# Scores of 64 queries or keys by 192 columns in six attention layers, and batches that enter each attention stage in pairs

### Which function is being tuned?

```python
x = L0_attn_x                                  # (8, 512, 128)
x = x + 0.5 * ffn0(ln(x))                      # 8 experts, top 1, d_ff 512
x = x + attn0(ln(x))                           # 6 layers, 16 heads of 8, window of 126 keys
x = x + 0.5 * ffn0(ln(x))
x = x + 0.5 * block1(ln(x))                    # causal attention, 16 heads, then 8 experts, top 2
x = x + rec1(ln(x))                            # a recurrence over 512 steps
x = x + 0.5 * block1(ln(x))

# attn0, each layer:
keys = concatenate([past, x], axis=1)          # one key of zeros ahead
scores = einsum('bqhd,bkhd->bhqk', q, k) / sqrt(8)
scores = where((delta >= 0) & (delta <= 125), scores, neg)   # delta: position of the query minus the key's
o = einsum('bhqk,bkhd->bqhd', softmax(scores), v)
x = ln(x + o @ Wo.T + bo); x = ln(x + gelu(x @ W1.T + b1) @ W2.T + b2)
```

### What does the change do?

In the layers each score matmul becomes two, for 64 queries each, into output partitions 0 to 63 and 64 to 127, with the 192 keys that these queries can see in place of 256 (66 and 130 in the first tile); each turned score matmul becomes two, for 64 keys each, with 192 queries for each of the two heads (128 and 64 in the last block). Columns outside are not written. Separately, batches enter the layers and both causal attentions in pairs: the first two are gathered, summed and normalized ahead of the stage, and the others between the stage's own instructions while the batches before them run. Barriers at these places go away, the causal attention's loops are written out, gathered rows go to the place of the expert weights, the weights of the recurrence go to another buffer, and the copy of rows for the transposes of the causal attention is left out.

```diff
                 def score(m, g, v, bank):
                     ...
-                    return pe.matmul(ps[:, bank, s.at(v):s.at(v) + s.kw],
-                                     Q[p][r][rows, v, s.tile * P:(s.tile + 1) * P],
-                                     K[p][r][rows, s.k0:s.k0 + s.kw], start=True, stop=True, skip_group_check=True)
+                    for h in range(2):
+
+                        lo, hi = (0, KPAD + 64 * (h + 1)) if s.padded else (64 * h, 64 * h + 192)
+                        q0 = s.tile * P + 64 * h
+                        m = pe.matmul(ps[64 * h:64 * h + 64, bank, s.at(v) + lo:s.at(v) + hi],
+                                      Q[p][r][rows, v, q0:q0 + 64], K[p][r][rows, s.k0 + lo:s.k0 + hi],
+                                      start=True, stop=True, skip_group_check=True)
+                    return m
                 def turned_score(m, k):
                     ...
-                    pe.matmul(ps[:, bank, 0:2 * t.w].rearrange("p (v q) -> p v q", q=t.w),
-                              K[p][r][rows, t.k0:t.k0 + P], Q[p][r][rows, 0:2, t.q0:t.q0 + t.w],
-                              start=True, stop=True, skip_group_check=True).then_inc(L.a_done, 1)
+                    out = ps[:, bank, 0:2 * t.w].rearrange("p (v q) -> p v q", q=t.w)
+                    for h in range(2):
+
+                        lo, hi = 64 * h, min(64 * h + 192, t.w)
+                        m = pe.matmul(out[64 * h:64 * h + 64, :, lo:hi], K[p][r][rows, t.k0 + lo:t.k0 + lo + 64],
+                                      Q[p][r][rows, 0:2, t.q0 + lo:t.q0 + hi], start=True, stop=True,
+                                      skip_group_check=True)
+                    m.then_inc(L.a_done, 1)
...
                 # GpSimd, ahead of a stage
-                for b in range(5):
+                for b in range(3):
                     gather(b)
-                roots(0)
-                for b in range(5, BATCHES):
-                    gather(b)
-                roots(1)
+                roots(use, 0, 2)
+                gather(3)
...
+            def enter(use, b, r, i):
+
+                if use == 2 or b >= E.PAIRS - 1:
+                    return
+                if (r, i) == (0, 3):
+                    roots(use, 2 * b + 2, 2)
+                if r and i in (0, 2) and b < E.PAIRS - 2:
+                    gather(2 * b + 4 + i // 2)
...
                 # VectorE
-                half = BATCHES // 2
-                for b in range(half + 1):
-                    summed(b)
-                dve.wait_ge(S1.rstd_ready, 2 * use + 1)
-                for b in range(half):
-                    normed(b)
-                for b in range(half + 1, BATCHES):
-                    summed(b)
-                dve.wait_ge(S1.rstd_ready, 2 * use + 2)
-                for b in range(half, BATCHES):
-                    normed(b)
+            def enter_first(use):
+                for b in range(2):
+                    if use < 2:
+                        summed(use, b)
+                for b in range(2):
+                    normed(use, b)
+
+            def enter(use, b, r, i):
+
+                if b < E.PAIRS - 1 and i in (1, 2):
+                    if r:
+                        normed(use, 2 * b + 1 + i)
+                    elif use < 2:
+                        summed(use, 2 * b + 1 + i)
...
             def causal_block(use, ph):
                 if use:
-                    norm_all(X, A)
-                    norm_all(A, H)
-                    for b in range(BATCHES):
-                        affine_by(H, arow, 2)(b, 0)
+                attention(cau, use * BATCHES, use * SHARED_PER_RUN)
                 barrier(dve, ph)
-                attention(cau, use * BATCHES, use * SHARED_PER_RUN, "dve causal")
...
-                run_batches(pe, "pe attention", (), stage)
+                for b in range(BATCHES):
+                    stage(b, b % 2, b == 0, b == BATCHES - 1)
```

More of the change, by code:

```diff
@@ L50 @@
 ROOT_AT = (1, 1)
-PER_TURN = {'dve causal': (26, 2), 'pool causal': (26, 2),
-            'pool moe 1': (26, 2), 'dve moe rows': (16, 2)}
+PER_TURN = {'pool moe 1': (26, 2), 'dve moe rows': (16, 2)}
 class Tally:
@@ L357, in weights_in, with __init__, roots, rows @@
         return 32 * ((SLOTS // self.RING) * use + j // self.RING + 1)
+class Entry:
+    PAIRS = BATCHES // 2
+    def __init__(self, sem):
+        self.var_ready = sem("in_var_ready")
+        self.rstd_ready = sem("in_rstd_ready")
+        self.ready = sem("in_rows_ready")
+    def roots(self, use, b):
+        return self.PAIRS * use + (b // 2 if use < 2 else min(b // 2, 1)) + 1
+    def rows(self, use, b):
+        return BATCHES * use + b + 1
 class RecurrencePhase:
@@ L511, in build @@
         b1s = take(SLOTS, CHUNKS)
-        slot_of, expert_of = take(TILES).bitcast(U32), take(SLOTS).bitcast(I32)
+        expert_of = take(SLOTS).bitcast(I32)
         assert at[0] <= 2 * TILES * P + 2 * 2 * 2 * TOKENS + 2 * 2 * (KPAD + TOKENS)
-        at[0] = 2 * TILES * P + 2 * 2 * 2 * TOKENS + 2 * 2 * (KPAD + TOKENS) + 2 * TPB * HEADS * 32
-        Y = take(TILES, P)
+        Y = w1.rearrange("p e (t k) -> p (e t) k", k=P)
+        slot_of = C[:, 0:TPB, :].rearrange("p a b -> p (a b)").bitcast(U32)
         at[0] = 2 * TILES * P
@@ L559, in build @@
         O4 = take(BATCHES, OUT)
[L560 removed]
+        at[0] = 2 * TILES * P + 2 * 2 * 2 * TOKENS + 2 * 2 * (KPAD + TOKENS) + 2 * TPB * HEADS * 32
         EX = take(BATCHES, TOKENS)
@@ L601, in build @@
         S1 = RoutedPhase(sem)
+        E = Entry(sem)
         R = RecurrencePhase(sem)
@@ L619, in build @@
         PH_MOE1 = 1
-        PH_INIT = 3
-        PH_LAYERS = 4
+        PH_LAYERS = 2
         PH_MOE2 = PH_LAYERS + 1
[L623 to L626, removed]
+        PH_CAUSAL1 = PH_MOE2 + 1
+        PH_REC = PH_CAUSAL1 + 3
+        PH_CAUSAL2 = PH_REC + 2
+        PH_END = PH_CAUSAL2 + 3
         CONSTANTS = 29
@@ L752, in _ @@
             routed_experts(1)
-            barrier(sp, PH_MOE2 + 1)
-            barrier(sp, PH_CAUSAL1)
+            sp.wait_ge(E.var_ready, 2 * BATCHES)
             load_router("L1")
             load_experts("L1")
-            sp.wait_ge(loaded, n[0])
-            barrier(sp, PH_CAUSAL1 + 1)
-            load(aw[:], d["rec_w"])
+            load(pos[:], d["rec_w"])
             load(fw1[:, 0:8], d["rec_f1"])
@@ L766, in _ @@
             sp.wait_ge(loaded, n[0])
-            barrier(sp, PH_CAUSAL1 + 2)
-            barrier(sp, PH_CAUSAL1 + 3)
+            for k in range(3):
+                barrier(sp, PH_CAUSAL1 + k)
             with sp.Fori(0, BATCHES) as b:
@@ L940, in layers, with attention @@
                                 affine(kind, b)
[L942 to L946, removed]
+                            enter(0, s, r, i)
+            def attention(S, u0):
                 def select(b, r, i):
@@ L959, in select @@
                         .then_inc(S.mask_done, 1)
-                def stage(b, p, first=False, last=False):
-                    if not last:
-                        rows(b + 1, 1 - p)
+                for b in range(BATCHES):
                     for r in range(2):
@@ L965, in stage @@
                             select(b, r, i)
-                            if (r, i) == ROOT_AT and not first:
+                            if (r, i) == ROOT_AT and b:
                                 rsqrt(TPB)
-                rows(0, 0)
-                run_batches(pool, name, (chain, norms), stage)
+                            enter(u0 // BATCHES + 1, b, r, i)
                 rsqrt(TPB)
@@ L1016, in routed_experts @@
                                             H[:, t, :], None).then_inc(S1.scattered, 16)
[L1018 to L1034, removed]
+                pool.wait_ge(S1.scattered, 16 * TILES * (use + 1))
@@ L1036, in routed_experts, with gather @@
+                if use == 0:
+                    chain.link(pool.memset(wqks[1], 0.0))
                 pool.wait_ge(S1.y_out, 16 * S1.MOVES * (use + 1))
-                for b in range(5):
+                for b in range(3):
                     gather(b)
-                roots(0)
-                for b in range(5, BATCHES):
-                    gather(b)
-                roots(1)
+                roots(use, 0, 2)
+                gather(3)
+            def gather(b):
+                for t in range(TPB * b, TPB * (b + 1)):
+                    pool.indirect_dma_start(Y[:, t, :], None, ys,
+                                            bass.IndirectOffsetOnAxis(ap=slot_of[:, t:t + 1], axis=0))\
+                        .then_inc(S1.g_in[b], 16)
@@ new lines, in roots @@
+            def roots(use, b, count):
+                n, at = TPB * count, TPB * b
+                once, twice, t = rstd[:, at:at + n], r2[:, at:at + n], nt[:, 0:n]
+                pool.wait_ge(E.var_ready, BATCHES * use + b + count)
+                chain.link(newton_rows(n, at))
+                chain.link(pool.tensor_tensor(t, once, once, ALU.mult))
```

(110 more changed lines are left out.)

34 lines of the change are left out of this document (8 added, 26 removed).

### Where does the old version spend its time?

The page is one execution under the profiler, slowest core; times in us unless marked ns, Lnnn a source line. Parts: engine busy times, 40 slices in busy tenths (PEclk is TensorE's granted clock), DMA queues, the critical chain, the costliest instruction groups (busy, mean ns, idle before and its releaser), DMA issues.

```text
span 5881.5 us, 102363 instructions
## 1 busy us (share of the span) xinstructions
PE 4376.8 (74%) x33740; PEld 2643.4 (45%) x33740; DVE 3417.4 (58%) x15593; ACT 2531.8 (43%) x5084; POOL 1739.8 (30%) x3446
## 2 busy tenths in 40 slices
PE   3589999999999999744899899930000018998999
PEld 3455555555555555434344477610000004444776
DVE  2277777777777777322566312269999975662111
ACT  1256766766676776412355343320000004553333
POOL 3235666666666666523122100000000001221000
PEclk9789999999999999867899799965555558997999
DMA  4400000000000000033100000020000000000000
GB/s 133 119 10 2 5 7 2 10 2 5 7 2 10 2 5 2 1 106 102 30 2 2 3 1 0 0 99 0 0 0 0 0 12 1 2 2 1 1 0 15
DMA packets 118039, 103.12 MB, mean 18 GB/s; under 512 B 20496, under 2 KB 94512, under 8 KB 117168
## 3 DMA queue, kind: packets, MB, share of 16 engines
q1 hardware_dynamic: 113456, 88.61, 5.1%
q0 software_dynamic: 4096, 8.40, 0.5%
HBM read 74.82 MB, written 22.15 MB: 16 GB/s over the span
## 4 chain that ended last, share of the span: by engine, by line
PE 65%; DVE 19%; ACT 7%; issue 4%; POOL 3%; DMA 1%; SPq 0%; DVEq 0%; ACTq 0%; POOLq 0%; PEldq 0%
PE ps L1542 8%; PE ps L1532 8%; PE ps L1220 7%; PE ps L1210 6%; PE ps L1259 5%; PE ps L1416 4%; PE ps L1404 4%; PE ps L1190 3%; PE ps L1200 3%; PE ps L1143 3%; PE ps L1101 3%; DVE arena L2618 3%; DVE arena L2596 3%; ACT arena L1777 3%; PE ps L1445 2%
## 5 line engine op out<-in xcount | busy, mean ns | idle before, releaser
L2097 DVE CUSTOM_DVE_ANT_0 arena<-ps,mask_win 128x256 f32<-128x256 f32 (+1 forms) x3072 | 1011.0, 386 | 321.6 <-PE ps L1210 307.2
L1759 ACT ACTIVATE arena<-ps 128x512 f32<-128x512 f32 (+1 forms) x1536 | 754.3, 544 | 616.2 <-PE ps L1220 614.5
L1220 PE MATMUL ps<-arena 32*128 32x512 f32 (+1 forms) x3072 | 889.0, 589 | 16.1 <-ACT arena L1759 10.1
L1210 PE MATMUL ps<-arena 32*128 32x256 f32 (+1 forms) x6144 | 833.2, 381 | 0.7 <-DVE arena L2097 0.6
L1687 PE MATMUL ps<-arena,ones 128*128 128x342 f32 x16 | 9.0, 738 | 865.8 <-DVE arena L2632 862.4
L1542 PEld LDWEIGHTS ps<-w,arena 128*128 128x128 f32 x4096 | 535.2, 191 | 231.5 <-issue 229.4
L2269 DVE CUSTOM_DVE_ANT_0 arena<-ps,mask_cau 128x512 f32<-128x512 f32 (+3 forms) x1024 | 449.1, 488 | 306.0 <-PE ps L1404 276.4
L1210 PEld LDWEIGHTS ps<-arena 32*128 32x128 f32 x6144 | 494.5, 185 | 256.8 <-DVE arena L2097 78.6
L2316 DVE SCALAR_TENSOR_TENSOR X<-ps,C,X 128x128 f32 (+1 forms) x512 | 144.3, 344 | 773.1 <-PE ps L1542 773.0
L1924 ACT ACTIVATE arena<-ps,eb 128x512 f32<-128x512 f32 x512 | 351.8, 687 | 559.9 <-PE ps L1532 559.9
L901 POOL TENSOR_SCALAR_AFFINE_SELECT arena<-arena 128x1024 f32<-128x1024 f32 x384 | 419.8, 1093 | 476.8 <-ACT arena L1759 467.4
(11 more groups left out here) (317 smaller groups left out, 8051.0 us busy)
## 6 DMA issues: line engine op xcount, KB each, us to landing
w<-in_L_w_dram SPq DMA_DIRECT2D x160, 256.0 KB, 3.1
arena<-xs SPq DMA_DIRECT2D x10, 512.0 KB, 6.2
ys<-arena SPq DMA_DIRECT2D x10, 512.0 KB, 4.8
xs<-zero SPq DMA_DIRECT2D x1, 2560.0 KB, 11.2
w<-in_L_w_dram SPq DMA_DIRECT2D x1, 2048.0 KB
scr_k<-arena SPq DMA_DIRECT2D x8, 256.0 KB, 2.1
scr_v<-arena SPq DMA_DIRECT2D x8, 256.0 KB, 2.3
scr_f<-arena SPq DMA_DIRECT2D x8, 256.0 KB, 2.3
```

Of the source, the lines that this page charges most:

```text
L1210: return pe.matmul(ps[:, bank, s.at(v):s.at(v) + s.kw], Q[p][r][rows, v, s.tile * P:(s.tile + 1) * P], K[p][r][rows, s.k0:s.k0 + s.kw], st ...
L1220: pe.matmul(ps[:, bank, 0:2 * t.w].rearrange("p (v q) -> p v q", q=t.w), K[p][r][rows, t.k0:t.k0 + P], Q[p][r][rows, 0:2, t.q0:t.q0 + t.w] ...
L1759: act.activation(PTs[m % L.SLOTS][:, k * w:(k + 1) * w], bank[:, 0:w], exp, scale=-1.0)\
L2097: x = dve.tensor_tensor_reduce(out=seen, in0=bank[:, s.at(v):s.at(v) + s.kw], in1=mask, scale=1.0, scalar=NO_SCORE, op0=ALU.add, op1=ALU.m ...
```

### How long did it take before?

| what | before |
|---|---|
| time, median of 3 runs | 5877.15 us |
| the profiled execution: its own time / its span | 5883.27 / 5881.5 us |
| TensorE matmul busy | 4376.8 us (74%) |
| VectorE busy | 3417.4 us (58%) |
| ScalarE busy | 2531.8 us (43%) |
| GpSimd busy | 1739.8 us (30%) |
| mean granted TensorE clock | 0.864 |

### Did it help?

The kernel now needs 2.4% less time.

The changed kernel takes 5739.39 us (median of 4 runs, 5736.84 to 5744.1) beside 5879.27 us for the kernel before: a ratio of 0.9764 (95% interval 0.9745 to 0.9783), 140 us less. One of the four runs of the kernel before fell in a slow state (6583.5 us); the ratio is taken without it. The time lies inside the forecast range and close to the forecast 5720 us.

A forecast was written before the change was run, and what follows sets the result against it. TensorE was taken to set the pace in the six layers and to stand still ahead of each attention stage. Scores 40 + entries 110 - 15 + loops and barriers 20 = 155 us off 5877, about 5720 us; range 5600 to 5835.

The forecast's parts named there:

- Scores: forecast 40 us: Score matmuls in the six layers: 60 us net from smaller brackets, less 20 for ring waits, gives 40 us off.
- 0.11 to 0.27 us: Saving claimed per full score bracket of 1.07 us in the layers; over 576 of them 63 to 155 us.
- the 38 us for issue: 192 short brackets in the layers issue twice the matmuls, perhaps 0.2 us each, costing 38 us.
- The pace of 0.04 us a record: Full score bracket: 16 records of the values' matmuls last 0.64 us, so 24 would take 0.96 us.
- The 20 us for waits: Score matmuls in the layers: ring waits on VectorE and ScalarE take back 20 of 60 us.
- Entries: forecast 110 us off and 15 back: Three standstills ahead of attention stages halve, 110 us off; moved work landing ahead of evictions gives 15 us back.
- the room: Running stages: VectorE, busy 71%, has room for the other six batches' entry work, with 15 us back.
- the loops and barriers: Attention loops written out and three barriers fewer per block: 20 us off.
- The other side: Score halves not streaming together, or issue binding: full bracket 1.5 times as long, 290 us more, near 6040 us; slower 0.09.

### Why the forecast came out right, and which of its terms were wrong

**The main cause.** Of the 140 us, the smaller score matmuls bring about 89: put alone into the kernel before, they take it from 5883.1 to 5794.3 us, all of it in the six layers (2178.3 to 2088.5 us). A full bracket (four score matmuls and two turned ones, 576 of them in the layers) lasts 0.83 us in place of 1.07, since its halves run side by side and each streams 192 columns in place of 256. The entries in pairs, alone, bring 68 (5814.7 us). Together they bring 140, 17 less than the sum.

**Scores: forecast 40 us, measured 89.** The prediction put 60 us on the score matmuls, after 38 taken off because 192 short brackets (those of a first tile or a last block, with fewer columns) issue twice the matmuls, and took another 20 off for waits on VectorE and ScalarE. So about 98 us stood for the full brackets. That one would save 0.11 to 0.27 us held: where nothing holds it, it saves 0.24, which would be 138 us. The step that failed is the 38 us for issue, which has the wrong sign: with both halves kept at all 256 columns, so that only the number of matmuls doubled, a full bracket took 1.05 us in place of 1.07, and in that one run the layers were 24 us shorter. The short brackets of the changed kernel got shorter too, by 0.05 us in the mean. The pace of 0.04 us a record, read off a row of 16 small matmuls of the values (0.64 us), does not hold for the scores: a short bracket that waits for nothing holds 24 records and lasts 0.61 us, and its 12 records took 0.65 before. The 20 us for waits failed the other way: they take back nearer 57.

**Why 89 and not 138.** Over 300 us of the timelines (1000 to 1300 us, from the start of each bracket to the next other matmul) the mean full bracket goes from 1.325 to 1.184 us, the mean short one from 0.853 to 0.801: 576 x 0.141 + 192 x 0.052 = 91 us, near the 90 that the layers show. The mean moves less than 0.24 because two of the twelve full brackets in each layer batch end when ScalarE has freed their bank: they lasted 2.37 to 2.41 us before and 2.41 to 2.84 after. I took the layer norm that ScalarE applies between the exponentials for the thief. Cut to a quarter it gives the kernel with the smaller scores 123 us, but it gives the kernel before 114, and the smaller scores are then worth 98 us. So that norm costs the kernel much, and takes only some 10 us from the change.

What holds these two brackets besides shows in part in the traces. The first of them keeps its length (2.41 us, and 1.27 with the norm cut, with either scores). The second grows by 0.46 us, from 2.37 to 2.83, and with the norm cut by as much, from 1.24 to 1.70. Ahead of it ScalarE's norm waits for the roots from GpSimd once the scores are smaller, and never in the kernel before. ScalarE of the kernel before, ScalarE with the smaller scores alone, and its waits there from 700 to 2300 us:

```profile
916.16 1.64 ACT L1777 ACTIVATE arena<-arena,r,rstd 128x128 f32<-128x128 f32 x4
```

```profile
931.29 1.65 ACT L1787 ACTIVATE arena<-arena,r,rstd 128x128 f32<-128x128 f32 x4 [0.35 <-POOL r L917]
```

```profile
ACT arena L1787 <- POOL r L917: 13.4, 38, 0.6
```

That is 0.35 of the 0.46 us, once in each layer batch. No run made these roots faster, so it is read from the trace and not shown by an experiment.

**Entries: forecast 110 us off and 15 back, measured 154 off and most of it back.** The prediction took half off each of three standstills, 15 us back for the work that moves into the running stages, since VectorE at 71% has room, and 20 off for attention loops written out and fewer barriers: 115 in all, where 68 were measured. Both main sizes were too small. The three standstills went from 75.9, 85.2 and 60.4 us to 28.2, 29.5 and 10.1: more than half, since two batches need two of eight norms and, in the first two standstills, two of eight gathers, and VectorE waits for GpSimd's roots once (10.4 us ahead of the layers) in place of twice (16.0). The step that failed is the room: VectorE's share of 71% was no measure of it, and GpSimd's work was not priced. In the layers the stage then ran longer by 60 us: 2148.8 us with both changes, 2088.5 with the scores alone. Leaving out VectorE's sums and norms of batches 2 to 7 in the first layer took 28.5 us off the layers, leaving out GpSimd's gathers and roots as well another 28.0; 4 us remain. (The split depends on the order, because GpSimd's roots wait for VectorE's statistics.) With the scores of before the same work cost 45 us, so the two changes disturb each other by 15 us, nearly all of the 17 by which the sum falls short. In the layers the early start of 48 us is thus given back: with the entries alone they are worth 3 us there, with the faster scores they lose 11. What remains of the entries comes from the standstills ahead of the two causal attentions, 55.7 and 50.3 us, of which these stages gave back 19.7 and 4.7. That this loss has the same two causes was not tried. Neither was why another 14 us go between the stages, nor what the loops and barriers, put at 20 us, are worth by themselves.

**How the loss comes about.** In the traces GpSimd and VectorE take their work in the order in which the program has it. In the changed kernel GpSimd's timeline shows the roots for the next two batches (305.68 to 315.04 us) ahead of the masks that the matmuls of the values need:

```profile
305.35 0.24 POOL L915 TENSOR_SCALAR_AFFINE_SELECT arena<-arena 128x16 f32<-128x16 f32 x1
305.68 0.23 POOL L875 TENSOR_SCALAR nv<-mv 128x8 f32<-128x8 f32 x1
...
315.04 0.20 POOL L1045 TENSOR_TENSOR r<-r,rstd 128x8 f32<-128x8 f32 x1
315.20 1.10 POOL L910 TENSOR_SCALAR_AFFINE_SELECT arena<-arena 128x1024 f32<-128x1024 f32 x1
316.36 1.10 POOL L915 TENSOR_SCALAR_AFFINE_SELECT arena<-arena 128x1040 f32<-128x1040 f32 x1
```

From 305.68 to 315.20 no mask is made, and the matmuls of the values for which the masks of 315.20 and 316.36 count start at 317.52. In the same way VectorE's sums and norms stand ahead of the row maxima, which free the banks for the next scores. TensorE's waits between 264 and 560 us in the changed kernel name both (who waited <- for whom: total us, times, longest):

```profile
PE ps L1277 <- POOL arena L915: 15.0, 5, 4.8
PE ps L1222 <- DVE arena L2107: 14.2, 11, 2.4
PE ps L1237 <- ACT arena L1773: 5.8, 7, 1.2
```

These 35 us are less than the 60. TensorE, held up like this, also had the lower of its two clocks (1.2 GHz) for part of the time: the granted clock was 0.76 from 314 to 414 us, and 1.00 in the kernel without the entry work. What the clock makes of the difference was not measured by itself.

**The chances.** That the total came out right was luck: a term forecast 49 us too small (scores, 40 for 89) met one forecast 47 us too large (entries, 115 for 68), and the 17 us by which the two disturb each other were not in the sum. The direction was not luck: both changes gain by themselves. The other side, that halves on the same 32 rows do not stream side by side and a bracket becomes 1.5 times as long, is ruled out by the 1.05 us of the bracket with both halves at all 256 columns, and by the 0.83 us at 192.

### What carries over to other kernels?

When work moves from a standstill into a running stage, do not price it by the mean busy share of the engines that take it on: look at which instruction of theirs stands next behind it in program order, and who waits for that one. A cut that removes a cost needs its control on the kernel before, or a cost that both kernels carry is taken for the reason of a difference. A matmul over a band can be cut to the band in column tiles without a price for the greater number, where the tiles stream side by side.

### What did the runs show of the hardware?

Matmuls on the same 32 rows, into output partitions 0 to 63 and 64 to 127, run side by side: with the halves kept at all 256 columns, a bracket of 24 records took 1.05 us, where 12 records of 128 output partitions took 1.07. There both halves stream the same columns; in the changed kernel they stream different ones, 192 each, and 24 records took 0.83 us, close to three quarters of 1.07 (0.80). Weight loads of 64 columns are shorter (mean 132 ns, 183 for 128 columns, from 700 to 2200 us). The Trainium skill, TensorEngine Tiling (Array Packing), section Tiling Modes, lists 32 rows by 64 columns as eight tiles that load and multiply independently of each other; this trace agrees.

VectorE's norm of four tiles took 1.11 us ahead of the stage in the kernel before, and 4.07 us inside it, while GpSimd made four masks of 1.1 us one after the other. VectorE of the kernel before, VectorE of the changed kernel, GpSimd of the changed kernel:

```profile
298.86 1.11 DVE L2419 TENSOR_SCALAR arena<-X,mv,r 128x128 f32<-128x128 f32 x4 [10.17 <-POOL r L1034]
```

```profile
323.36 4.07 DVE L2437 TENSOR_SCALAR arena<-X,mv,r 128x128 f32<-128x128 f32 x4
```

```profile
322.86 1.10 POOL L910 TENSOR_SCALAR_AFFINE_SELECT arena<-arena 128x1024 f32<-128x1024 f32 x1
324.04 1.10 POOL L915 TENSOR_SCALAR_AFFINE_SELECT arena<-arena 128x1040 f32<-128x1040 f32 x1
325.09 1.09 POOL L910 TENSOR_SCALAR_AFFINE_SELECT arena<-arena 128x1024 f32<-128x1024 f32 x1
326.25 1.10 POOL L915 TENSOR_SCALAR_AFFINE_SELECT arena<-arena 128x1040 f32<-128x1040 f32 x1
```

Each of VectorE's four operations lasted about as long as one mask. The changed kernel has the same norm also beside no mask, ahead of the stage, and beside two (at 315.20 and 316.36 us, shown above):

```profile
259.67 1.16 DVE L2437 TENSOR_SCALAR arena<-X,mv,r 128x128 f32<-128x128 f32 x4 [10.39 <-POOL r L1045]
315.28 2.78 DVE L2437 TENSOR_SCALAR arena<-X,mv,r 128x128 f32<-128x128 f32 x4 [1.50 <-POOL r L1045]
```

So it took 1.16 us beside none, 2.78 beside two and 4.07 beside four. The Trainium skill, SBUF — State Buffer, section Who interferes with whom, says that a tensor_scalar of VectorE can need the pair of ports that it shares with GpSimd, and that whichever of the two comes first keeps it for its whole instruction; this trace agrees in what it shows, a norm that grows with the number of masks beside it, though no run here moved the masks to prove it.
